# Moving the high and low parts of batch 1's first normalised rows from periods 7 to 10 into periods 10 to 14

**Trace summary.** One profiled execution on the slowest core, in us unless ns is written; L12 is line 12 of the kernel. 1 busy time (PEld: TensorE's weight loads), 2 busy tenths in 40 slices (PEclk: granted clock), 3 DMA queues, 4 the chain that ended last, 5 costly groups with the idle time before them and its releaser, 6 DMA issues.

```text
span 447.9 us, 12339 instructions
## 1 busy us (share of the span) xinstructions
PE 427.4 (95%) x4513; PEld 308.2 (69%) x4513; DVE 359.7 (80%) x995; ACT 349.4 (78%) x643; POOL 342.2 (76%) x305
## 2 busy tenths in 40 slices
PE   8989999899999999999999999998999989999994
PEld 4557777687877888778788787886866444554563
DVE  5978798688898889888888998998866778545567
ACT  4688999889899899989989979989846456743441
POOL 5677999997699986769999896874324894486692
PEclk9999999999999999999999999999999999999999
DMA  8466426658132694334349332257110000000001
GB/s 288 153 204 200 135 60 187 141 149 211 26 119 65 186 224 140 100 71 133 95 130 212 98 95 61 84 158 129 25 25 0 1 1 2 0 1 0 25 23 49
DMA packets 57020, 44.86 MB, mean 100 GB/s; under 512 B 35768, under 2 KB 48512, under 8 KB 56960
## 3 DMA queue, kind: packets, MB, share of 16 engines
q1 hardware_dynamic: 56352, 43.41, 35.9%
q10 hardware_dynamic: 608, 0.66, 0.4%
HBM read 23.93 MB, written 11.54 MB: 79 GB/s over the span
## 4 chain that ended last, share of the span: by engine, by line
PE 66%; POOL 12%; DVE 7%; issue 5%; ACT 4%; DMA 3%; SPq 2%; DVEq 0%; ACTq 0%; POOLq 0%
PE ps L574 11%; PE ps L489 10%; PE ps L491 9%; PE ps L490 9%; PE ps L555 5%; PE ps L557 5%; PE ps L820 3%; PE ps L598 3%; PE ps L602 3%; PE ps L600 3%; POOL raw L1686 2%; POOL rot L1686 2%; PE ps L850 2%; POOL rot L1705 2%; POOL on_l L1710 1%
## 5 line engine op out<-in xcount | busy, mean ns | idle before, releaser
L1392 DVE SCALAR_TENSOR_TENSOR pl<-ps,ph 128x512 f16<-128x512 f32 (+1 forms) x128 | 105.1, 821 | 21.9 <-ACT ph L1036 18.5
L1029 ACT ACTIVATE prob<-prob,least 128x512 f32<-128x512 f32 (+3 forms) x256 | 122.5, 554 | 0.0
L1384 DVE CUSTOM_DVE_ANT_0 prob<-ps,causal 128x512 f32<-128x512 f32 (+3 forms) x256 | 117.4, 484 | 5.1 <-PE ps L557 3.9
L1036 ACT ACTIVATE ph<-ps 128x512 f16<-128x512 f32 (+1 forms) x128 | 86.8, 700 | 20.2 <-PE ps L574 17.9
L574 PE MATMUL ps<-ident,prob 128*128 128x128 f32 x640 | 81.8, 274 | 0.7 <-DVE pl L1392 0.6
L555 PE MATMUL ps<-kT_h,qT 128*128 128x512 f16 (+3 forms) x256 | 76.2, 300 | 3.6 <-DVE least L1384 2.7
L574 PEld LDWEIGHTS ps<-ident,prob 128*128 128x128 f32 x640 | 68.9, 141 | 1.9 <-DVE pl L1392 1.3
L557 PE MATMUL ps<-kT_l,qT 128*128 128x512 f16 (+3 forms) x256 | 69.7, 299 | 0.0
L598 PE MATMUL ps<-vh,ph 128*128 128x65 f16 x640 | 64.9, 195 | 0.4 <-DVE pl L1392 0.4
L600 PE MATMUL ps<-vl,ph 128*128 128x64 f16 x640 | 64.9, 193 | 0.0
L602 PE MATMUL ps<-vh,pl 128*128 128x65 f16 x640 | 64.8, 193 | 0.0
(11 more groups left out here) (224 smaller groups left out, 998.7 us busy)
## 6 DMA issues: line engine op xcount, KB each, us to landing
spill<-rot SPq DMA_DIRECT2D x20, 512.0 KB, 3.2
wst<-chunks SPq DMA_DIRECT2D x30, 256.0 KB, 4.2
qT<-spill SPq DMA_DIRECT2D x15, 512.0 KB, 3.6
kT_h<-spill SPq DMA_DIRECT2D x6, 256.0 KB, 3.8
xs<-x SPq DMA_DIRECT2D x2, 512.0 KB, 5.7
oT<-wmod SPq DMA_DIRECT2D x2, 512.0 KB, 8.8
raw<-chunks SPq DMA_DIRECT2D x4, 256.0 KB, 4.8
out<-xs SPq DMA_DIRECT2D x4, 256.0 KB, 2.1
```

The source lines that it names most:

```text
L1029: act.activation(prob[:, m % 2, c], prob[:, m % 2, c], ACT.Exp, bias=least[:, m % 2, qt:qt + 1], scale=-1.0).then_inc(exp_done, 1)
L1384: ins = dve.tensor_tensor_reduce(prob[:, m % 2, at:at + w], ps[:, bank, off:off + w], causal[:, S - w:S], -1.0 / HD ** 0.5, 3.0e38, ALU.ad ...
L1392: dve.scalar_tensor_tensor(out=pl[:, m % 2, c], in0=ps[:, PT_BANK:PT_BANK + 3, :].rearrange("p a b -> p (a b)")[:, c], scalar=PROB_SCALE, ...
```

**Starting point.**

- time, median of 3 runs: 450.34 us (448.81 to 452.63)
- span of the profiled execution: 447.9 us
- PE busy: 427.4 us (95%)
- DVE busy: 359.7 us (80%)
- ACT busy: 349.4 us (78%)
- POOL busy: 342.2 us (76%)
- PE's share of the chain that ended last: 66% (POOL 12%, DVE 7%, issue 5%, ACT 4%)
- granted clock of TensorE, 40 slices: 9 tenths or more in all

**Task.**

```python
h = _layernorm(x) * (1 + ca) + sa
q, k, v = h @ Wq.T, h @ Wk.T, h @ Wv.T          # 32, 8 and 8 heads of 64
q, k = apply_rope(q), apply_rope(k)
logits = where(causal, q @ k.T / 8, min)
x = x + ga * (softmax(logits) @ v @ Wo.T)
h = _layernorm(x) * (1 + cb) + sb
x = x + gb * ffn(h)       # top 2 of 8 experts; act = silu(h1) * h3; out = act @ w2.T + act @ A2.T @ B2.T * 2
```

**Change tried.** The high part of the first half of batch 1's rows is made by ACT in period 10 instead of 7, that of the second half in period 12 instead of 9. The low parts are made by POOL in periods 12 and 14 instead of 8 and 10, and there behind the low part of the attention output instead of ahead of it. The high parts of chunks 8 and 12 are made in periods 4 and 10 instead of 3 and 9; their low parts follow in periods 5 and 11 instead of 4 and 10. The loads into the slots of these chunks, which are tied to SPLIT_AT, come a period later too.

```diff
-SPLIT_AT = [None] * 6 + [-1, 1, 3, 5, 7, 8, 9, 11, 13, 14, 18, 20, 24, 28] + [30 + 2 * i + 2 * (i > 3) for i in range(FFN_CHUNKS)]
+SPLIT_AT = [None] * 6 + [-1, 1, 4, 5, 7, 8, 10, 11, 13, 14, 18, 20, 24, 28] + [30 + 2 * i + 2 * (i > 3) for i in range(FFN_CHUNKS)]
 XN2_AT, GATES_AT = (6, 8), 21
+XN2_HIGH_AT, XN2_LOW_AT = (10, 12), (12, 14)
...
# ACT, in each period n
-                if n - 1 in XN2_AT:
-                    second_high(XN2_AT.index(n - 1))
+                if n in XN2_HIGH_AT:
+                    second_high(XN2_HIGH_AT.index(n))
...
# POOL, in each period n
-                if n - 2 in XN2_AT:
-                    k = XN2_AT.index(n - 2)
+                if n >= 2 and n % 2 == 0 and n < HEADS:
+                    output_low(n // 2 - 1)
+                if n in XN2_LOW_AT:
+                    k = XN2_LOW_AT.index(n)
                     pool.wait_ge(hh_ready, DK + k + 1)
                     pool.tensor_tensor(hT_l[:, 1, k, :], hT[:, k, :], hT_h[:, 1, k, :], ALU.subtract).then_inc(hl_second, 1)
-                if n >= 2 and n % 2 == 0 and n < HEADS:
-                    output_low(n // 2 - 1)
```

**Outcome.** Run time stayed within half a per cent, up by 0.38%.

| | kernel before | kernel after |
|---|---|---|
| time, median of 22 runs | 450.35 us | 452.27 us |
| ratio of times (95% interval) | 1 | 1.0038 (1.0019 to 1.0056) |
| span of the profiled execution | 447.9 us | 449.2 us |
| PE busy | 427.4 us (95%) | 427.0 us (95%) |
| ACT busy | 349.4 us (78%) | 349.4 us (78%) |

The change makes the kernel slower by 0.38%, which is 1.7 us of 450.35 (0.9 to 2.5 us by the interval). The ratio goes by the fast runs alone, without one of 889.49 us of the kernel before, and is a little nearer to 1 than that of the two medians, which are 1.9 us apart. No engine has more to do: busy times differ by less than 1 us (most on DVE, 359.7 and 360.5 us), and only the order of the jobs differs.

What follows compares the result with a forecast made beforehand. PE was taken to set the pace, with POOL running behind it; PE's gain in periods 8 to 10 is lost waiting in period 12. 0.9 us more on 450.34 gives 451.2 us, between 448.3 and 453.2.

Steps and rivals of the forecast that it cites:

- Direction and sum: POOL's low part of chunk 12, behind the rotary sums, ends near 95.55 us; PE leaves period 12 0.9 us later.
- A gain that is swallowed by the next wait: Whatever PE wins in periods 8 to 10, it waits again in period 12 at step 40.
- What holds PE in periods 8 and 10: PE's waits, up to 0.9 and 2.2 us, come from late ACT; moving three copies returns most of 3.1 us.
- Row splits in the later periods: Row splits arriving in POOL's periods 12 and 14 are wanted only in period 17 and should cost nothing.
- The other side: POOL comes to chunk 12 some 3 us earlier, so PE keeps its 3.1 us: 447.3 us; no separate chance given.

**Why the prediction was right, and where it was not.**

**The main cause.** Row splits are here the high and low parts of batch 1's rows; a chunk is a block of weights that is split in the same way. The change is slower because the low part of weight chunk 12 was put into POOL's period 11, where it stands behind the rotary sums (and behind the products of period 10). It is ready at 95.37 us instead of 90.37, and the projection step that reads it, the only one of period 12, starts at 95.47 instead of 94.67. PE's work in the attention periods behind it keeps that delay (0.8 to 1.0 us). With this one job moved ahead of the two sums, and nothing else altered, the step starts at 92.76 us and the kernel takes 448.41 us, a ratio of 0.9944 (0.9918 to 0.9970) to the kernel before, where the change as made has 1.0038 (1.0019 to 1.0056). That kernel still has chunk 8's later split and the later loads, so these are not the cost. Nor are the row splits: moved alone they give 448.59 us, ratio 0.9950.

**Direction and sum: right.** The prediction was 0.9 us more, by one line of reckoning: POOL's sums had ended at 97.75 us, three jobs of 1.12 us leave the queue ahead, so the low part runs from 94.4 to 95.55 and the step follows. It ran from 94.22 to 95.37. The profile after is 0.17 us ahead of the one before from the first head on, well ahead of the change; with that taken off, the estimate hits within 0.02 us. What made it so exact is that POOL had no recorded idle time from 55 to 92 us: on such an engine the end of a job follows from the jobs ahead of it.

The Trainium skill (PSUM — Partial Sum Buffer, section "Engine vs sequencer instructions") says that the queues of ScalarE, VectorE and GpSimd are strictly first in, first out. The traces agree: POOL took the low part at 94.22 us, right behind the second sum, although PE had been waiting for it since 92.86.

**A gain that is swallowed by the next wait: right.** PE came to the step 1.8 us earlier than before, waited 2.60 us there, and left 0.8 us later. A stall that is removed ahead of a deadline set by another engine moves the wait and does not shorten the run. So the sum did not hang on how much PE would win ahead of the step, which the prediction had too high.

**What holds PE in periods 8 and 10: wrong in part.** The prediction put PE's waits of up to 0.9 and of 2.2 us down to ACT making three more copies, chunk 12's among them, and expected most of 3.1 us back. It was about half: PE won 1.64 us by period 11 (1.81 less the 0.17 of the start). ACT, before, had finished chunk 12's copy at 81.51 us and then stood still for 1.22 us until POOL's rotary sum was there at 82.69. With the chunks in their old periods and the row splits alone moved, PE still started period 12 1.74 us earlier (1.64 with that run's own head start of 0.10 taken off); with the chunks alone moved it still waited 2.00 us in period 10. So the chunk's move, the part that costs, bought nothing. The gain fits one row split off POOL (1.12 us, ahead of the sum that ACT waits for) and one off ACT (from the rotation copy to the probabilities 1.49 us before and 0.97 after, 0.52 less), 1.64 together. That is read from the traces; those two were not tried separately.

**Row splits in the later periods: right.** That they are wanted only in period 17 and should cost nothing holds: with them alone moved PE's lead of 1.74 us at period 12 is still 1.82 at period 15 (105.30 against 107.12 us). The prediction left room for a little to be lost again to ACT; no such loss shows.

**Not foreseen, without effect.** Chunk 8's low part, a period later too, ended at 68.71 us and its projection step waited 0.17 us for it. The wait for DVE at the transposes of period 8 then fell from 0.91 to 0.18 us, and the delay was gone.

**The size.** The runs give 1.7 us more (0.9 to 2.5), and the forecast of 0.9 lies at the interval's lower edge. At the end of the attention periods the trace has 0.78 us (0.95 with the head start taken off), and 1.26 at PE's last product. The rest comes in the feed-forward part, whose code the change does not touch. Whether that recurs was not tried, so the cause of this remainder stays open. The records give one lead. At the mean granted clock that is commonest in both kernels, 0.996, the medians are 450.62 us (13 of the 29 runs of the kernel before that were taken with the experiments) and 451.71 us (13 of the 22 of the kernel after), 1.1 us apart. Of the runs after, 7 of 22 had a mean clock of 0.992 or less and a median of 454.48 us; before it was 5 of 29. So few runs do not show that the change brings these about.

**The other side.** The prediction gave 447.3 us (450.34 less 3.1 is 447.24) if POOL were to reach chunk 12 some 3 us earlier. With that job put ahead of the sums it ends 2.7 us earlier, and the kernel took 448.41 us: PE then keeps its gain, but by the trace that gain was 1.64 us and not 3.1.

**What to carry to other kernels.**

When a job moves to a later period, look for the first reader of its result and for what now stands ahead of it on its engine; a period's name says nothing of the time when a busy engine runs a period behind the others. On an engine without idle time the new end can be added up from the rows to a tenth of a microsecond, and jobs there should go by their deadline: a split of 1.16 us that is wanted now belongs ahead of sums that can wait. When a change has two parts, ask of each alone what it buys: here one part gained about 2 us, and the other only cost.

**What the runs showed that was not expected.**

In one run TensorE's clock fell after a short wait. This is the kernel with the chunks alone moved, from 86.5 to 91 us, with the granted clock behind the five engines' busy times (PE, PEld, DVE, ACT, POOL; instructions in brackets), then DMA share and GB/s:

```profile
86.50:91.00 4.50, 4.45 (x26) 3.51 (x27) 3.01 (x10) 2.61 (x7) 4.50 (x3) 0.62 1.08 239
```

and the same stretch of the kernel before:

```profile
86.50:91.00 4.50, 4.50 (x65) 4.04 (x63) 4.07 (x14) 3.70 (x8) 4.50 (x4) 1.00 0.97 230
```

In the kernel with the chunks alone moved the clock was lowest from 87 to 90 us:

```profile
87.00:90.00 3.00, 3.00 (x16) 2.11 (x15) 1.73 (x4) 1.73 (x5) 3.00 (x3) 0.50 0.93 238
```

The granted clock was 0.50 there, the lower of the two levels (1.2 of 2.4 GHz), soon after PE's wait of 2.00 us, which had ended at 86.55; the output products started 0.21 us apart instead of 0.11. Before, a wait of 2.18 us at the same place left the clock at full, and so did the wait of 2.60 us in the kernel after, which ended at 95.47:

```profile
95.40:100.00 4.60, 4.53 (x52) 3.69 (x52) 2.37 (x9) 1.92 (x4) 4.60 (x4) 1.00 0.48 105
```

So the length of the wait alone did not decide it. In the kernel with the chunks alone moved, PE came to its next product with the values 1.48 us later, relative to before, than one head earlier (91.07 against 88.98 us; 0.61 us behind at the head ahead). It cost nothing in the end: the step that waits for chunk 12's low part took it up, with 1.55 us of waiting in place of some 3 (1.55 and 1.48 together).

A wait on a semaphore can also stand in the profile as "issue". PE's 2.60 us ahead of the projection step of period 12 have no releaser there. What it waited for was named by the end of POOL's job, 0.10 us ahead of PE's start, and by the run with that job moved, in which the wait is gone.
